# Folding the projections of one cross-attention layer, and reading three expert numbers with one load

## The chip, the cores and the metric

The kernel runs on one core of a Trainium2 chip. The metric is the device time of one execution in microseconds (us). Three executions of the kernel before took 2220.18, 2222.42 and 2231.65 us; the median is 2222.42 us.

## The reference, cut to what matters

Four layers, each a gated cross-attention followed by eight experts of which every token uses two. `x` and `ctx` hold 8 batches of 256 tokens with 256 channels, in float32. Layer 2 is the one whose attention is changed. It has one head of 256 channels, so its scores are scaled by 1/16:

```python
xn = layer_norm(x)                       # layer 2
q = xn @ Wq.T + bq
k = ctx @ Wk.T + bk
v = ctx @ Wv.T + bv
p = softmax(q @ k.T * 0.0625)            # 256 x 256 in each batch
x = x + tanh(gate) * ((p @ v) @ Wout.T + bout)
x = x + tanh(ffn_gate) * experts(layer_norm(x))   # top 2 of 8
```

## The kernel before, in words

**Attention of layer 2** (`whole_attention`). It works batch by batch, in steps written out by hand: each engine has its own list of jobs and waits for semaphores. TensorE turns (transposes) the context `c` and the normalised `x` of one batch, projects them to `k`, `v` and `q`, makes the scores (`qk`), turns the probabilities (`pT`), weighs the values (`o`) and projects the result out (`y`). Each of `k`, `v`, `q`, `qk`, `o`, `y` is four matmuls of 128 by 128 with 256 columns, which the trace counts as eight; each turn is four transposes of 128 by 128. Step `s` makes the scores of batch `s` and the projections of batch `s + 1`.

The results go through two rings of four PSUM banks, `s` and `t`. ScalarE empties the banks of the `s` ring (copies of `cT`, `kT`, `xT`, `oT`, `qT` with its bias, and the exponentials), VectorE those of the `t` ring (the values with their bias row at L1772, the turned probabilities at L1824, the result at L1780 and L1785). In between VectorE adds what the experts of layer 1 gave (`vector_combine`, L588), normalises (L234), and prepares the routing of layer 2: its groups of batches are (0, 2), (2, 4), (4, 6), (6, 7) and (7, 8). For each but the last, `vector_choose` (L434 to L485) picks two experts per token and `vector_slots` gives each token its place in the expert's list. GpSimd gathers layer 1's results during the first steps. SyncE loads contexts and, a step each, 2 MB of expert weights.

Lines of the profile: L1596 turns `c` and `x`, L1606 makes `k` (reading `a_cT`) and `q` (reading `a_xT`), L1615 `v`, L1624 the scores, L1633 `pT`, L1642 `o`, L1651 `y`. L343 and L350 are the router's turn and logits.

**Experts of layers 1 and 2** (`routed_layer`). 39 tiles of 128 rows are worked through two at a time in a loop (`each_pair`). Tile `j` turns the next rows (L2105), multiplies with the first matrices of its own expert (L2135), then with the second matrix for the rows of tile `j - 1` (L2111), and turns its hidden rows (L2147). The expert's number comes from a table in SBUF, which TensorE's sequencer reads into a register (L2116). It reads the numbers of `j` and of `j - 1` anew in each tile, behind `turn_rows` and ahead of L2135:

```python
                    turn_rows(1 - u)
                    first = isinstance(i, int) and i + u == 0
                    e = expert_of(j)
                    e_before = None if first else expert_of(j - 1)
                    pe.wait_ge(h_done, CREDIT + HD * j)
```

Of the kernel before, what the change touches and what calls it, by code (L numbers as in the profile page):

```python
# [18 lines left out]
P = 128  # L19
BATCH = 8  # L20
# [112 lines left out]
class Prefetch:  # L133


    def __init__(self, nc, kept, layer, w, ctx_in):
# [26 lines left out]
        if cfg is None or cfg.bias:  # L163
            place("bq", (query_width // P,), w["bq"])
            place("bv", (heads_width,), w["bv"].partition_broadcast(P))
# [1271 lines left out]
WHOLE_S_KINDS = ("x", "c", "qk", "q", "k", "o", "f_turn")  # L1437


def whole_attention(nc, kept, ctx_in, w, pre, next_weights, head, route):  # L1440
# [4 lines left out]
    RS, RT = 4, 4  # L1445

    before, after = defaultdict(list), defaultdict(list)
    for e in range(1, BATCH):
        after[e - 2] += [("newest_x", e, 0), ("x_ask", e, 0)]
    for b in range(BATCH):  # L1450
        after[b + 1].append(("f_ask", b, 0))
        before[b + 2].append(("f_normed", b, 0))
        after[b + 2] += [("f_turn", b, 0), ("f_logits", b, 0)]
    for k, (b0, b1) in enumerate(route.choose_groups[:-1]):
        after[b1 + 1].append(("f_exp", b0, k))
        before[b1 + 2].append(("f_choose", b0, k))
        after[b1 + 2].append(("f_count", b0, k))
    STEPS = max(max(after), BATCH) + 1
# [3 lines left out]
    def number(kind, e, n):  # L1462
        if kind in WHOLE_S_KINDS:
            s_at[kind, e, n] = len(s_at)
        elif kind in ("y", "pT", "v", "f_logits", "f_count"):
            t_at[kind, e, n] = len(t_at)

    for kind in ("c", "k", "v", "x", "q"):
        number(kind, 0, 0)
    for s in range(STEPS):  # L1470
        if s + 1 < BATCH:
            number("c", s + 1, 0)
        if 0 < s <= BATCH:
            number("y", s - 1, 0)
        if s < BATCH:
            number("qk", s, 0)
        if s + 1 < BATCH:
            number("k", s + 1, 0)
            number("x", s + 1, 0)
        if s < BATCH:  # L1480
            number("pT", s, 0)
        if s + 1 < BATCH:
            number("v", s + 1, 0)
            number("q", s + 1, 0)
        if s < BATCH:
            number("o", s, 0)
        for kind, e, n in after[s]:
            number(kind, e, n)

    ctx = ExitStack()  # L1490
    with ctx:
# [13 lines left out]
        bqs = sb("bqs", [P, DK])  # L1505
# [3 lines left out]
        cT = sb("cT", [P, DK, SEQ])  # L1509
# [24 lines left out]
        def s_bank(n):  # L1534
            return s_ring[n % RS]
# [1525 lines left out]
```

## Time and profile before

| | |
|---|---|
| Median of three executions | 2222.42 us |
| The profiled execution: its time, its span | 2220.56 us, 2218.8 us |
| TensorE busy with matmuls | 1967.6 us (89%) |
| VectorE, ScalarE, GpSimd busy | 1222.3, 718.0, 224.2 us |
| Loop of layer 1's experts | about 820 to 1077 us |
| Attention of layer 2 on TensorE | 1079.0 to 1283.4 us |
| Last routing of layer 2, then the loop of its experts | 1283.4, 1308.5 to 1628 us |

The span begins at the first instruction of the profile, and all times are counted from there. "PEclk" is the share of TensorE's full clock that was granted: 1.00 is 2.4 GHz, 0.50 is 1.2 GHz. A matmul's busy time in the timeline reaches from its start to the end of the last of its group, so groups overlap by about 0.2 us; the distance of two starts is what a group costs.

### The profile page before, as it was taken

To read this page: it belongs to the slowest core of one execution; us is meant where nothing else is said; L and a number is where in the kernel's file an instruction comes from. 1 tells how busy PE (TensorE), PEld (TensorE's weight loads), DVE (VectorE), ACT (ScalarE), POOL (GpSimd) and SP (SyncE) were. 2 spreads that over 40 slices of the span, in tenths; PEclk is the share of its full clock that TensorE was granted. 3 is DMA by queue.
4 is the path that set the end of the run, shared out by engine and by line. 5 is a ranking of instruction groups with operands and counts; after the bars stand their busy time and mean duration, and the time that the engine had idled before them with its cause. 6 is when DMAs were issued, how large, how long until landed. Compare 5 with 4: busy or idle time off the path is not lost. (4 is left out here: it accounts for less than half of the span.)

```text
span 2218.8 us, 30950 instructions
## 1 busy us (share of the span) xinstructions
PE 1967.6 (89%) x9735; PEld 1317.0 (59%) x9736; DVE 1222.3 (55%) x3291; ACT 718.0 (32%) x1601; POOL 224.2 (10%) x237
## 2 busy tenths in 40 slices
PE   7999878789987999999767649999979999999999
PEld 5666555557755655555456527777755566655665
DVE  5888675557767423333246544444436776677553
ACT  5666442555543110000133311111124444333211
POOL 1100211021011200000411120000021111000000
PEclk9999889999999999999888669999999999999999
DMA  7733003321201311111442243333321110000001
GB/s 207 234 118 130 20 11 105 112 68 58 68 24 48 105 48 40 40 40 40 147 142 90 90 142 116 115 115 115 115 81 31 35 31 25 15 11 29 15 1 38
DMA packets 145523, 167.34 MB, mean 75 GB/s; under 512 B 15225, under 2 KB 124802, under 8 KB 145410
## 3 DMA queue, kind: packets, MB, share of 16 engines
q1 hardware_dynamic: 136658, 144.62, 20.7%
q0 software_dynamic: 8192, 20.98, 2.9%
q8 instruction: 67, 1.10, 0.2%
q14 instruction: 46, 0.38, 0.1%
q10 hardware_dynamic: 560, 0.27, 0.0%
HBM read 111.03 MB, written 50.59 MB: 73 GB/s over the span
## 5 line engine op out<-in xcount | busy, mean ns | idle before, releaser
L2135 PE MATMUL r_bank<-r_w,r_xgT 128*128 x624 | 288.9, 606 | 16.2 <-issue 15.0
L2111 PE MATMUL r_bank<-r_w,r_hT 128*128 x936 | 214.9, 379 | 1.9 <-DVE r_hT L2292 1.9
L2111 PEld LDWEIGHTS r_bank<-r_w,r_hT 128*128 128x128 f32 x936 | 177.7, 190 | 58.9 <-issue 38.7
L1403 DVE COPY a_probsT<-a_t 128x512 f32<-128x512 f32 x320 | 205.2, 682 | 6.7 <-PE a_t L1045 3.9
L1045 PEld LDWEIGHTS a_t<-kept_ident,a_probs 128*128 128x128 f32 x1280 | 142.5, 145 | 107.1 <-issue 70.7
L1045 PE MATMUL a_t<-kept_ident,a_probs 128*128 128x128 f32 x1280 | 183.3, 287 | 25.1 <-DVE a_probsT L1403 24.9
L2135 PEld LDWEIGHTS r_bank<-r_w,r_xgT 128*128 128x128 f32 x624 | 113.8, 192 | 140.6 <-issue 140.6
L1029 PE MATMUL a_s<-a_kT,a_qT 32*128 32x256 f32 (+2 forms) x1024 | 183.5, 466 | 10.8 <-ACT a_probs L1183 4.6
L1060 PE MATMUL a_o_bank<-a_probsT,a_v 128*64 128x256 f32 (+1 forms) x1280 | 172.4, 402 | 8.8 <-ACT a_o_raw L1205 7.2
L2186 ACT ACTIVATE r_h<-r_bank 128x512 f32<-128x512 f32 x78 | 46.6, 597 | 288.2 <-DVE r_bank L2282 288.2
L1177 ACT ACTIVATE a_probs<-a_s,a_negmax 128x512 f32<-128x512 f32 x128 | 86.9, 683 | 145.0 <-DVE a_negmax L1382 143.1
L1187 ACT ACTIVATE a_probs<-a_s,a_negmax 128x256 f32<-128x256 f32 x256 | 102.3, 473 | 95.9 <-DVE a_negmax L1386 95.6
L1386 DVE CUSTOM_DVE_ANT_0 a_s<-a_s,a_mask_bias 128x256 f32<-128x256 f32 x256 | 101.2, 457 | 51.6 <-PE a_s L1029 33.9
L1029 PEld LDWEIGHTS a_s<-a_kT,a_qT 32*128 32x128 f32 (+1 forms) x1024 | 86.9, 188 | 64.3 <-issue 38.3
L1060 PEld LDWEIGHTS a_o_bank<-a_probsT,a_v 128*64 128x64 f32 (+1 forms) x1280 | 76.5, 130 | 65.9 <-issue 35.4
L969 PE MATMUL a_s<-a_xT,kept_weights 128*128 128x256 f32 x448 | 106.3, 390 | 0.0
L2861 DVE SCALAR_TENSOR_TENSOR kept_x<-d_y,d_gate,kept_x 128x256 f32<-128x256 f32 x144 | 64.3, 483 | 71.7 <-PE d_y L2788 71.7
L1382 DVE TENSOR_REDUCE a_negmax<-a_s 128x1 f32<-128x512 f32 x128 | 82.3, 684 | 31.9 <-PE a_s L1029 31.1
L2188 ACT ACTIVATE r_silu<-r_bank 128x512 f32<-128x512 f32 x39 | 23.3, 597 | 234.9 <-PE r_bank L2135 234.9
L2287 DVE TENSOR_TENSOR r_h<-r_silu,r_bank 128x512 f32<-128x512 f32 x39 | 26.8, 688 | 130.0 <-PE r_bank L2135 130.0
L969 PEld LDWEIGHTS a_s<-a_xT,kept_weights 128*128 128x128 f32 x448 | 84.4, 194 | 20.8 <-issue 5.3
L556 POOL DMA_INDIRECT slots_in<-f_xn,f_slot x64 | 62.6, 978 | 318.1 <-DVE f_slot L500 301.0
(278 smaller groups left out, 3124.9 us busy)
## 6 DMA issues: line engine op xcount, KB each, us to landing
slots_in<-a_zeros SPq DMA_DIRECT2D x8, 2048.0 KB
r_w<-in_f_w SPq DMA_DIRECT2D x16, 1024.0 KB
r_w<-in_f_w SPq DMA_DIRECT2D x24, 512.0 KB
f_xT<-in_f_b SPq DMA_DIRECT2D x21, 512.0 KB, 3.7
r_xg<-slots_in SPq DMA_DIRECT2D x82, 128.0 KB, 2.0
f_xn<-in_f_b SPq DMA_DIRECT2D x20, 512.0 KB, 3.7
slots_out<-r_y SPq DMA_DIRECT2D x78, 128.0 KB, 1.7
half_in<-a_zeros SPq DMA_DIRECT2D x8, 1024.0 KB, 10.3
```

The source lines that it names most:

```text
L969: last = nc.tensor.matmul(out, weight[:, k, c * P:(c + 1) * P], src[:, k, :], start=(k == 0), stop=(k == DK - 1))
L1029: last = nc.tensor.matmul(out, qT[rows, e % 2, m, c, t * P:(t + 1) * P], kT[rows, e % 2, c, :], start=True, stop=True)
L1045: last = nc.tensor.transpose(bank[:, n * P:(n + 1) * P], src, ident[:, :])
L1060: last = nc.tensor.matmul(o_bank[g * R:(g + 1) * R, 0:SEQ], v[:, e % 2, kt, h, :], probsT[:, half, i, kt, :], start=(kt == 0), stop=(kt == ...
L1177: last = nc.scalar.activation(probs[:, g % PROBS, i, :], bank[:, :], ACT.Exp, bias=negmax[:, g % 4, i, 0:1], accum_out=sums[:, e % 2, t_on ...
L1187: last = nc.scalar.activation(probs[:, g % PROBS, i, cols], bank[:, cols], ACT.Exp, bias=negmax[:, g % 4, i, t:t + 1], scale=-1.0)
L1382: ins = nc.vector.tensor_reduce(negmax[:, g % 4, i, 0:1], s_bank(n)[:, :], AX_X, ALU.max, negate=True)
L1386: ins = nc.vector.tensor_tensor_reduce(out=cols, in0=cols, in1=mask_bias[:, b % 2, t, :], scale=-1.0, scalar=3e38, op0=ALU.add, op1=ALU.mi ...
L1403: nc.vector.tensor_copy(dst, t_bank(n)[:, :].rearrange("p (k n) -> p k n", k=KT)).then_inc(t_free, 1)
L2111: last = nc.tensor.matmul(d_bank[:, 0:D], hT[u][:, m, :], resident.second[:, bass.ds(e, 1), m, :], start=(m == 0), stop=(m == M - 1))
L2135: last = nc.tensor.matmul(b_banks[c][:, :], xgT[u][:, k, :], weight[:, bass.ds(e, 1), k, cols], start=(k == 0), stop=(k == DK - 1))
L2861: nc.vector.scalar_tensor_tensor(out=kept.x[:, tile, :], in0=y_bank[t][:, 0:D], scalar=gate[:, tile, e:e + 1], in1=kept.x[:, tile, :], op0 ...
```

## The change

In the attention of layer 2 two pairs of matrices are multiplied with each other once, at the start: `Wq` with `Wk` to `w_scores`, and `Wv` with `Wo` to `w_values`, the latter scaled by tanh of the gate. After that the query is multiplied with the turned context itself, so the projection `k` goes, and weighing the values gives the layer's result, so the projection `y` goes. The biases fold too, in seven small matmuls, into `q_shift` and the row `y_shift`, which VectorE adds when it takes the values out of PSUM. The turned probabilities go to ScalarE; the rings are now five and three banks; `cT` and the values have two buffers. The order of jobs is rewritten: `x` is normalised two batches ahead, the count of a group comes a step later, and `vector_choose` stands at the end of a step instead of ahead of `finish`.

In `routed_layer` one load per pair reads three expert numbers (`j - 1`, `j`, `j + 1`), at the head of the pair.

```diff
     LAYER = 2
     SCALE = 0.0625
-    RS, RT = 4, 4
+    RS, RT = 5, 3
...
+    def first_jobs(s):
+        context = [("c", s + 1), ("x", s + 1)] if s + 1 < BATCH else []
+        scores = [("qk", s)] if s < BATCH else []
+        return scores + context if s == 0 else context + scores
+
+    def second_jobs(s):
+        return ([("v", s + 1), ("q", s + 1)] if s + 1 < BATCH else []) + ([("pT", s)] if s < BATCH else [])
...
             def weigh(e):
-                pe.wait_ge(t_free, max(t_at["pT", e, 0], t_at["v", e, 0]) + 1)
-                bank = s_turn("o", e)
+                taken("pT", e)
+                pe.wait_ge(t_free, t_at["v", e] + 1)
+                bank = t_turn("y", e)
...
-            front("c", 0)
+            turn("c", 0)
             pe.wait_ge(pre.landed, pre.total)
-            project("k", 0)
+            fold("fold_qk", wq, wk)
+            fold("fold_vo", wv, wo)
+            fold_biases()
+            pe.wait_ge(folded, 1)
             values(0)
-            front("x", 0)
-            project("q", 0)
+            turn("x", 0)
+            queries(0)
...
             for s in range(STEPS):
-                if s + 1 < BATCH:
-                    front("c", s + 1)
-                if 0 < s <= BATCH:
-                    project_out(s - 1)
-                if s < BATCH:
-                    scores(s)
...
+                for kind, e in first_jobs(s):
+                    work(kind, e)
+                for k in counts[s]:
+                    route.tensor_count(pe, t_turn("f_count", k), k).then_inc(t_full, 1)
+                for kind, e in second_jobs(s):
+                    work(kind, e)
...
+            def fold_out():
+                act.wait_ge(s_full, s_at["fold_bias", 0] + 1)
+                nc.scalar.copy(w_scores, halves(s_bank("fold_qk", 0)[:, :])).then_inc(s_free, 1)
+                nc.scalar.activation(w_values, halves(s_bank("fold_vo", 0)[:, :]), ACT.Copy,
+                                     scale=tanh_g[:, LAYER:LAYER + 1]).then_inc(s_free, 1)
...
             def finish(e):
+                dve.wait_ge(s_free, s_at["qk", e] + 1)
                 step(nc.vector.reciprocal(rsums[:, :], sums[:, e % 2, :]))
                 bank = full("y", e)
                 for t in range(TB):
-                    part = bank[:, t * D:(t + 1) * D]
-                    last = nc.vector.scalar_tensor_tensor(out=part, in0=part, scalar=rsums[:, t:t + 1],
-                                                          in1=bo[:, :], op0=ALU.mult, op1=ALU.add)
-                step(last)
-                for t in range(TB):
                     tile = e * TB + t
                     last = nc.vector.scalar_tensor_tensor(out=kept.x[:, tile, :], in0=bank[:, t * D:(t + 1) * D],
-                                                          scalar=tanh_g[:, LAYER:LAYER + 1],
-                                                          in1=kept.x[:, tile, :], op0=ALU.mult, op1=ALU.add)
...
+                                                          scalar=rsums[:, t:t + 1], in1=kept.x[:, tile, :],
+                                                          op0=ALU.mult, op1=ALU.add)
...
-            def expert_of(j):
-                return nc.tensor.value_load(table[0:1, bass.ds(j, 1)], min_val=0, max_val=E - 1)
+            def experts_of(j, n):
+                _, experts = nc.values_load_multi_w_load_instructions(
+                    table[0:1, bass.ds(j, n)], engines=[mybir.EngineType.PE], min_val=0, max_val=E - 1,
+                    skip_runtime_bounds_check_because=CLAMPED)
+                return list(experts)
...
             def body(i, tiles):
+                if isinstance(i, int) and i == 0:
+                    experts = [None] + experts_of(0, tiles)
+                else:
+                    experts = experts_of(2 * i - 1, tiles + 1)
                 for u in range(tiles):
...
-                    e = expert_of(j)
-                    e_before = None if first else expert_of(j - 1)
+                    e_before, e = experts[u:u + 2]
```

What this moves is seen in the order in which each engine's instructions stand. First TensorE in the attention of layer 2, one step in the middle (step 3, from the turn of batch 4's context `a_c_raw`). The program before has eleven groups there, in which `x4` is four matmul instructions:

```order
1097 L1596 MATMUL a_s<-kept_ident,a_c_raw 128x128 x4
1098 L1651 MATMUL a_t<-kept_weights 128x256 x4
1099 L1624 MATMUL a_s<-a_kT,a_qT 128x256 x4
1100 L1606 MATMUL a_s<-a_cT,kept_weights 128x256 x4
1101 L1596 MATMUL a_s<-kept_ident,a_xn 128x128 x4
1102 L1633 MATMUL a_t<-kept_ident,a_probs 128x128 x4
1103 L1615 MATMUL a_t<-kept_weights,a_cT 128x256 x4
1104 L1606 MATMUL a_s<-a_xT,kept_weights 128x256 x4
1105 L1642 MATMUL a_s<-kept_weights,a_v 128x256 x4
1106 L343 MATMUL a_s<-kept_ident,f_xn 128x128 x4
1107 L350 MATMUL a_t<-f_router,f_xT 128x8 x4
```

The changed program at the same place (its L1605 turns, L1653 makes scores, L1635 `v`, L1644 `q`, L1662 `pT`, L1672 weighs, L346 and L353 are the router's):

```order
1079 L1605 MATMUL a_s<-kept_ident,a_c_raw 128x128 x4
1080 L1605 MATMUL a_s<-kept_ident,a_xn 128x128 x4
1081 L1653 MATMUL a_s<-a_cT,a_qT 128x256 x4
1082 L1635 MATMUL a_t<-kept_weights,a_cT 128x256 x4
1083 L1644 MATMUL a_s<-a_xT,kept_weights 128x256 x4
1084 L1662 MATMUL a_s<-kept_ident,a_probs 128x128 x4
1085 L346 MATMUL a_s<-kept_ident,f_xn 128x128 x4
1086 L1672 MATMUL a_t<-kept_weights 128x256 x4
1087 L353 MATMUL a_t<-f_router,f_xT 128x8 x4
```

The rows of `y` (L1651) and of `k` (L1606 with `a_cT`) are gone; the turn of `x` stands right behind that of `c`, and the router's turn stands between `pT` and the weighing.

Second VectorE, where the first group's choice ends (end of step 4 in the changed program: L488 is the choice's last instruction, L234 and L237 the normalisation of batch 6, L1805 to L1816 `finish` of batch 4):

```order
1438 L479 TENSOR_TENSOR f_picked<-f_hot,f_gate_rows 128x32 x2
1439 L482 TENSOR_REDUCE f_raw_gates<-f_picked 128x4 x2
1440 L488 TENSOR_SCALAR kept_gates<-f_raw_gates,kept_tanh_g 128x2x4
1441 L234 RECIPROCAL a_rstd<-a_rstd 128x2
1442 L237 TENSOR_SCALAR a_xn<-kept_x,a_moments,a_rstd 128x256 x2
1443 L1805 RECIPROCAL a_rsums<-a_sums 128x2
1444 L1809 SCALAR_TENSOR_TENSOR kept_x<-a_t,a_rsums,kept_x 128x256 x2
1445 L1816 BN_STATS kept_x_stats<-kept_x 128x6 x2
1446 L406 COPY f_score<-a_t 128x16
1447 L215 BN_AGGR f_moments<-kept_x_stats 128x2 x2
```

In the program before, the choice stood between the two normalisations and `finish`, ahead of the copy of the turned probabilities; now the normalisation of `x`, `finish` and the next maximum stand behind it.

Third TensorE at the head of a pair in the loop of layer 1's experts (`r_xg` are the rows, `r_w` the matrices; ISA rows are register and wait instructions). Before:

```order
976 L1963 UNCONDITIONAL_BRANCH
977 L1963 ISA
978 L2125 ISA
979 L2105 MATMUL r_bank<-kept_ident,r_xg 128x128 x2
980 L2116 ISA
981 L2116 TENSOR_LOAD f_table
982 L2116 ISA x3
983 L2116 TENSOR_LOAD f_table
984 L2116 ISA x2
985 L2135 ISA
986 L2135 MATMUL r_bank<-r_w,r_xgT 128x512
```

And in the changed program:

```order
972 L1991 UNCONDITIONAL_BRANCH
973 L1991 ISA
974 L2144 TENSOR_LOAD f_table
975 L2159 ISA
976 L2160 REGISTER_ALU
977 L2133 MATMUL r_bank<-kept_ident,r_xg 128x128 x2
978 L2169 ISA
979 L2169 MATMUL r_bank<-r_w,r_xgT 128x512
```

The two loads between the turn and the first matmul are gone here and in the second tile of the pair; one load stands ahead of the turn.

## Rows read from the trace of the kernel before

**Rows 1.** Page: engine, busy us, share of the span, instructions.
```profile
PE 1967.6 (89%) x9735; PEld 1317.0 (59%) x9736; DVE 1222.3 (55%) x3291; ACT 718.0 (32%) x1601; POOL 224.2 (10%) x237
```

**Rows 2.** Windows: stretch, us, busy us (instructions) by engine, PEclk, DMA share, GB/s.
```profile
1079.00:1100.60 21.60, 11.67 (x37) 8.66 (x37) 7.37 (x22) 4.35 (x9) 16.02 (x17) 0.69 0.61 201
1100.60:1124.10 23.50, 6.89 (x32) 5.22 (x32) 1.50 (x4) 3.65 (x10) 14.96 (x16) 0.72 0.59 196
1124.10:1258.80 134.70, 107.05 (x470) 88.87 (x471) 75.13 (x255) 50.44 (x101) 15.75 (x16) 0.83 0.35 118
1142.20:1158.30 16.10, 13.59 (x73) 11.49 (x72) 10.51 (x33) 9.46 (x18) 0.00 (x0) 1.00 0.42 147
1189.50:1206.60 17.10, 11.22 (x36) 9.19 (x37) 8.67 (x31) 4.51 (x7) 2.00 (x2) 0.50 0.14 51
1258.80:1283.40 24.60, 12.42 (x48) 10.10 (x46) 17.37 (x90) 8.33 (x12) 5.83 (x6) 0.50 0.09 33
1283.40:1308.50 25.10, 0.24 (x3) 0.16 (x3) 11.30 (x56) 1.50 (x2) 9.81 (x10) 0.50 0.67 216
```

**Rows 3.** Waits of PE, 1079 to 1308 us: total, times, longest.
```profile
PE a_s L1642 <- DVE kept_weights L1824: 14.5, 3, 6.1
```

**Rows 4.** Timeline of PE in a step at full clock; start, us, work, [idle before].
```profile
1144.91 1.89 PE L1624 MATMUL a_s<-a_kT,a_qT 128*128 128x256 f32 x8
1146.63 1.89 PE L1606 MATMUL a_s<-a_cT,kept_weights 128*128 128x256 f32 x8
1157.42 1.03 PE L350 MATMUL a_t<-f_router,f_xT 128*128 128x8 f32 x8 [2.27 <-issue]
```

**Rows 5.** Timelines of PE and ACT around the longest wait.
```profile
1106.96 1.89 PE L1615 MATMUL a_t<-kept_weights,a_cT 128*128 128x256 f32 x8
1124.69 3.66 PE L1606 MATMUL a_s<-a_xT,kept_weights 128*128 128x256 f32 x8 [15.84 <-ACT a_xT L1711]
...
1124.05 0.59 ACT L1711 COPY a_xT<-a_s 128x512 f32<-128x512 f32 x1 [6.42 <-DMA r_w_raw<-in_f_w]
```

**Rows 6.** Groups by line, DVE and ACT, 1079 to 1308: count, busy, mean ns.
```profile
L588 DVE SCALAR_TENSOR_TENSOR kept_x<-r_w,kept_gates,kept_x 128x256 f32<-128x256 f32 x32 | 14.0, 480 | 3.3 <-DMA r_w<-slots_out,kept_y_slot 3.1
L1780 DVE SCALAR_TENSOR_TENSOR a_t<-a_t,a_rsums,kept_weights 128x256 f32<-128x256 f32 x16 | 7.1, 488 | 0.3
L234 DVE TENSOR_SCALAR a_xn<-kept_x,a_moments,a_rstd 128x256 f32<-128x256 f32 x16 | 5.9, 409 | 0.3
L1824 DVE COPY kept_weights<-a_t 128x512 f32<-128x512 f32 x8 | 5.5, 692 | 18.4 <-remote 18.1
...
L225 ACT ACT_TABLE_LOAD x10 | 12.8, 1283 | 0.2
L1711 ACT COPY a_xT<-a_s 128x512 f32<-128x512 f32 x8 | 4.7, 586 | 8.6 <-DMA r_w_raw<-in_f_w 6.4 <-issue 2.2
```

**Rows 7.** Timeline of DVE: the first choice's first and last instruction.
```profile
1183.71 0.06 DVE L434 MEMSET f_cum<- 128x4 uint32 x1
...
1189.74 0.23 DVE L485 TENSOR_SCALAR kept_gates<-f_raw_gates,kept_tanh_g 128x8 f32<-128x8 f32 x1
```

**Rows 8.** Timeline of PE in layer 1's loop: three tiles' first matmuls.
```profile
951.44 3.69 PE L2135 MATMUL r_bank<-r_w,r_xgT 128*128 x8 [0.66 <-issue]
957.69 3.69 PE L2135 MATMUL r_bank<-r_w,r_xgT 128*128 x8 [0.18 <-issue]
964.42 1.98 PE L2135 MATMUL r_bank<-r_w,r_xgT 128*128 x4 [0.65 <-issue]
```

**Rows 9.** Lines of the table loads: count, duration in ns min/median/max.
```profile
L2116 PEldq TENSOR_LOAD <-f_table x156: 294/301/318, 819.9 to 1620.3; - x156
L2469 PEldq TENSOR_LOAD <-f_table x20: 530/550/799, 380.8 to 427.2; - x20
```

**Rows 10.** Windows of layer 1's and layer 2's loop, columns as in rows 2.
```profile
835.00:1073.00 238.00, 224.06 (x811) 135.40 (x811) 74.66 (x147) 22.10 (x37) 0.00 (x0) 1.00 0.13 41
1308.00:1628.00 320.00, 315.90 (x1328) 219.86 (x1328) 131.07 (x234) 46.58 (x78) 0.00 (x0) 0.99 0.36 112
```

More of the change, by code:

```diff
@@ L1458, in whole_attention, with turn_step @@
-    STEPS = max(max(after), BATCH) + 1
-    s_at, t_at = {}, {}
[L1462 to L1469, printed above, removed]
-    for s in range(STEPS):
+    RS, RT = 5, 3
+    GROUPS = route.choose_groups[:-1]
+    STEPS = BATCH + 3
+    def turn_step(b):
+        return min(b + 2, BATCH)
@@ L1487, in whole_attention @@
-        for kind, e, n in after[s]:
-            number(kind, e, n)
+            number(t_at, "y", s)
+        for b in turns[s]:
+            number(t_at, "f_logits", b)
+        for k in last_counts[s]:
+            number(t_at, "f_count", k)
     ctx = ExitStack()
@@ L1565, in _ @@
             kept.clear_retired()
-            for k in range(len(route.choose_groups) - 1):
+            for k in range(len(GROUPS)):
                 route.pool_scatter(pool, k)
@@ L1700, in halves @@
+                return s_bank(kind, e)
             def halves(a):
@@ L1807, in _ @@
             norm.ask(step, 1, 2)
+            norm_x(1)
             for s in range(STEPS):
+                if 0 < s <= BATCH:
+                    finish(s - 1)
+                if s > 0:
+                    for b in turns[s - 1]:
+                        route.vector_logits(dve, step, full("f_logits", b), b)
+                        dve.sem_inc(t_free, 1)
+                if 0 < s <= BATCH:
+                    route.norm.ask(step, s - 1, s)
                 if s < BATCH:
                     take_max(s)
-                if s + 1 < BATCH:
-                    norm_x(s + 1)
@@ L1813, in _ @@
-                for kind, e, n in before[s]:
-                    if kind == "f_normed":
-                        route.vector_normed(dve, step, e)
-                        continue
-                    if n == 0:
-                        dve.wait_ge(route.consts_in, 16 * len(route.consts))
-                    route.vector_choose(dve, step, n)
-                if 0 < s <= BATCH:
-                    finish(s - 1)
-                if s < BATCH:
-                    bank = full("pT", s)
-                    nc.vector.tensor_copy(probsT[:, :, :], bank[:, :].rearrange("p (k n) -> p k n", k=TB)).then_inc(t_free, 1)
+                for b in turns[s][:1]:
+                    route.vector_normed(dve, step, b)
@@ L1842 @@
+                for k, (b0, b1) in enumerate(GROUPS):
+                    if b1 + 2 == s:
+                        if k == 0:
+                            dve.wait_ge(route.consts_in, 16 * len(route.consts))
+                        route.vector_choose(dve, step, k)
+                for b in turns[s][1:]:
+                    route.vector_normed(dve, step, b)
+                if s + 2 < BATCH:
+                    norm_x(s + 2)
 class Resident:
@@ L1904, in routed_layer @@
     COUNT_AT = D
+    CLAMPED = "the table is clamped to its last entry when it is made"
     ctx = ExitStack()
```

310 lines of the change are left out of this document (156 added, 154 removed).

## The prediction, made before the changed kernel ran

> **What bounds the kernel now.** I read the page first: TensorE is busy for 89% of the span [rows 1], so over the whole kernel its work is the bound. That average hides the two places that the change touches. So next came the windows of the attention of layer 2 [rows 2]: from 1079.0 to 1283.4 us TensorE is busy for 138.0 of 204.4 us (11.67 + 6.89 + 107.05 + 12.42), and the granted clock is between 0.50 and 0.83 of full speed in these four stretches. Here the bound is the hand-over between engines. The waits and the timeline name the largest pieces: 15.84 us ahead of the query's projection [rows 5], and 14.5 us in three waits of L1642 for VectorE's copy of the turned probabilities, which stood behind `vector_choose` [rows 3, 7]. The clock comes on top: behind one of these waits (1189.5 to 1206.6 us) it was 0.50, its lower level of 1.2 GHz, for 17.1 us on end [rows 2].
>
> The loop of layer 1's experts is another matter: TensorE is busy for 224.06 of 238 us at full clock, VectorE for 74.66 [rows 10]. What is left between tiles is the sequencer: the first matmul of a tile waits 0.66 and 0.18 us in turn for its own issue [rows 8].
>
> **Part one: what a step of the attention costs afterwards.** At full clock a group of eight matmuls costs 1.72 us (starts at 1144.91 and 1146.63 [rows 4]). A turn has a quarter of the columns, so about 0.43; the router's logits at most 1.03. Before, a step has six groups (v, q, qk, k, o, y), four turns and the logits: about 13.0, and the best complete step lasts 16.1 with 13.59 busy [rows 2]. Afterwards it has four groups (qk, v, q, weighing): 6.88 + 1.72 + 0.95 = 9.55.
>
> What isn't hidden: weighing waits for the turned probabilities, which ScalarE now copies behind the query's bank. Two banks at 0.59 [rows 6] are 1.17, and TensorE has only two turns (0.86) to fill that. With hand-overs I choose 1.05 for the gap (0.6 to 1.5 would do), so 10.6 for a step.
>
> Does VectorE keep up? In that best step it is busy for 10.51 us [rows 2]. It loses one pair of multiply-adds (2 x 0.488) and the copy (0.69) [rows 6]: 8.85, plus the pauses between dependent instructions, which I put at 1.5 to 2. It just keeps up; with `x` normalised two batches ahead nothing waits for it in steps 1 to 4. ScalarE's table loads (1.28 each [rows 6], two a step, as Exp is preloaded) lie at the end of its step, behind the router's copy.
>
> **Where the choice goes.** `vector_choose` takes 6.26 us (1183.71 to 1189.97 [rows 7]). It no longer holds up the copy of the probabilities, which goes to another engine. But what is late next is the normalisation of batch 6 and `finish` of batch 4, which stand behind the choice. VectorE has about 1 us to spare, so the turn of `x` for batch 6 is some 5.2 us late, in step 5, and TensorE's own queue behind that turn with it. Behind a wait of this size the clock fell before; four us of the work at 0.50 cost 2 more. The second choice stands at the end of step 6, where no batch is left to normalise; it delays the maximum of the last scores, and I take 11 instead of 10.6 for step 7.
>
> **The prologue.** The fold adds two groups and seven small matmuls to TensorE, and four copies to ScalarE (about 1.8 by 0.59 a bank), and takes one group away. TensorE is busy for 11.67 of 21.6 us there [rows 2], waiting for the gathered results of layer 1, so the fold has some 10 us of cover and needs 4 to 8, the latter at half clock. VectorE takes the first values behind the first additions instead of ahead: 0.5 us on the path. Without that cover the fold would cost up to 8.
>
> **The wait of 15.84 us.** The trace gives ScalarE's copies as its cause, but those were themselves idle until 1124.05 although the matmuls that they wait for were issued before 1109 [rows 5]; the stretch has GpSimd's gathers (14.96 us busy) and transfers at 196 GB/s [rows 2]. I can't name the mechanism. The change moves neither the gathers nor the loads, so I let it return at the same time: step 0 is held until 1124.1.
>
> **The sum of part one**, by the windows of rows 2. Until 1100.6: +0.5. Until 1124.1: 0. From 1124.1 to the end of the last weighing, 134.7 before: the rest of step 0 is two groups at half clock or near it, a turn, a copy, a weighing and hand-overs (8.4); four steps of 10.6; step 5 with 10.6 + 5.2 + 2; step 6 with 10.6; step 7 with 11: 90.2, so -44.5. The tail of 24.6 loses the copy of `o`, the projection `y` and a pair of multiply-adds (0.59 + 1.8 + 0.98): -3.4. The 25.1 until layer 2's loop stay. In all -47.4.
>
> **Part two: one load of three numbers.** One load takes 0.301 us, the load of two in layer 0's loop 0.550 [rows 9]; by that step three take about 0.80. No row shows three; if the load were paid per instruction, 0.30, and three single ones 0.90 are the other end. I choose 0.80, since a second value cost nearly a second load. Before, a pair of tiles lasts 12.98 us (951.44 to 964.42 [rows 8]): at the rate seen above [rows 4] a tile's matmuls are 3.44 (eight of 512 columns) + 1.72 (eight of 256) + 0.65 (six turns of 128) = 5.8 us, 11.6 for the pair, so about 1.4 us go to the sequencer. Of the four loads (1.2) with their register instructions the turn covers a part. Afterwards the second tile has none, and the one at the head of the pair starts while TensorE still works off the turn of the hidden rows. I take 0.8 us a pair; 1.2 would be nearly all of the gap, 0.55 if the load at the head shows. The loop makes 19 pairs: -15 (-11 to -22). Layer 2's loop has TensorE busy for 315.90 of 320 us [rows 10]: its loads hide under a tile's longer queue of matmuls, 0.
>
> The Trainium skill, page "DMA: Bandwidth & Descriptors", section "Latency and other measured facts", states a floor of about 600 ns for a `tensor_load`. By that a pair would drop from four times 0.6 to 0.6, an estimate of 1.8 us or 34 us for the loop. The trace has single loads at 0.301 us, so I keep to the rows.
>
> **The forecast**: 2220.56 - 47.4 - 15 = 2158 for an execution like the profiled one. The median of before is 1.9 us above that execution, so 2160.
>
> **The rivals.**
> *The long wait does not return.* For: no instruction of the program explains it, and folding changes what is in flight. Then step 0 ends about 11.5 us after 1101.1 (8.2 of work, the gap of 1.05, 2.2 for half clock) instead of at 1132.5: 19.9 less, 2140. Against: the gathers and loads that surround it are untouched.
> *Only TensorE's own work is saved.* Seven steps lose two groups each (24 us), the tail 3.4, the loop 15, and the waits find new places: 2180. For: in a chain of four engines the removed wait often turns up elsewhere, and the choice does. Against: the copy no longer stands behind the choice.
> *The load at the pair's head shows in full*, and the loop gains nothing: 2175. For: the turn now stands behind it. Against: it begins while earlier matmuls run.
> *Slower, by the clock.* If the gap ahead of each weighing is enough for the clock to stay at 0.50, a step is 2 x 9.55 + 1.05 = 20.2, and seven of them add 67: 2227. For: 17.1 us at 0.50 in one row [rows 2]. Against: that followed a wait of 6.1 [rows 3], and the best step, with a pause of 2.27 [rows 4], was granted 1.00. It decides from some 9 us a step more than I reckon.
>
> **How the numbers follow.** I give the forecast 0.46, the wait that does not return 0.24, work alone 0.16, a loop without gain 0.07, the clock 0.05 and something unforeseen 0.02. The range has to take in the second case (2140, with the loop's upper end 2133) and the third (2180): 2132 to 2186. The bound for "same" is 0.5%, 11 us, about what can be told from no change: faster 0.93, same 0.03, slower 0.04.
>
> **What would show it.** Starts of the context's turns 10 to 11 us apart in steps 1 to 4, at a clock of 0.9 or more; one wait of about 5 us ahead of a turn of `x`, for L237, in step 5; the attention ending near 1236 (1216 without the long wait) and layer 2's loop starting 25 us later; pairs of layer 1's loop near 12.2 us with no issue wait in the second tile; layer 2's tiles unchanged. I am wrong if VectorE runs behind from step 1 on (then each step is 12 or more and ends in its waits), if ScalarE's table loads come ahead of a copy that TensorE needs, or if idle time of more than 2 us appears in every step.

## The result, and the profile after

The changed kernel takes 2166.76 us (median of eight executions, 2165.02 to 2173.19), against 2222.03 us for the kernel before beside it. The ratio is 0.9749 (95% interval 0.9730 to 0.9768), 55 us less. Its profiled execution took 2166.13 us with a span of 2164.4 us, 54.4 less than the span of before.

Where the 54.4 us came from is read best by stage. The marks are the first turn of each loop and of each attention on TensorE, so each column is the time from one mark to the next:

| us | until layer 1's loop | layer 1's loop | attention of layer 2, its last routing | layer 2's loop | the rest | span |
|---|---|---|---|---|---|---|
| before | 818.8 | 260.2 | 229.6 | 322.9 | 587.3 | 2218.8 |
| changed | 822.5 | 240.3 | 191.8 | 319.9 | 589.9 | 2164.4 |
| difference | +3.7 | -19.9 | -37.8 | -3.0 | +2.6 | -54.4 |

The first and the last column hold nothing that was changed. Over the profiles shown below they lie between 815.6 and 824.8 and between 587.1 and 602.3 us, so 6 us there tell nothing.

The first row of the page shows TensorE still at 89% of a shorter span, as in [rows 1]; that share alone would have hidden everything:

```profile
PE 1931.2 (89%) x9637; PEld 1293.5 (60%) x9638; DVE 1212.9 (56%) x3268; ACT 714.8 (33%) x1605; POOL 223.6 (10%) x237
```

The windows of the changed kernel, cut where those of [rows 2] were cut (until the first scores could start; the long waits; until the end of the last weighing; the tail; the last routing), and below them layer 1's loop. Columns are the stretch, its us, the busy us of PE and PEld (TensorE's matmuls and weight loads), DVE (VectorE), ACT (ScalarE) and POOL (GpSimd), the granted clock, the DMA share and GB/s:

```profile
1062.80:1083.80 21.00, 15.67 (x54) 11.37 (x54) 7.40 (x23) 4.26 (x8) 15.53 (x16) 0.68 0.63 206
1083.80:1110.60 26.80, 5.46 (x16) 4.27 (x16) 1.59 (x4) 3.93 (x11) 15.25 (x16) 0.63 0.32 93
1110.60:1204.60 94.00, 76.51 (x381) 65.28 (x382) 64.68 (x237) 49.51 (x107) 10.85 (x11) 0.89 0.53 185
1204.60:1232.00 27.40, 7.14 (x37) 6.04 (x35) 15.69 (x84) 5.71 (x10) 9.79 (x11) 0.54 0.14 49
1232.00:1254.60 22.60, 0.24 (x3) 0.16 (x4) 11.17 (x55) 1.50 (x2) 10.66 (x11) 0.50 0.69 233
822.50:1062.80 240.30, 231.97 (x861) 142.04 (x861) 80.68 (x157) 23.28 (x39) 0.00 (x0) 1.00 0.16 49
```

The prediction put these five stretches at 22.1, 23.5, 90.2, 21.2 and 25.1 us, 182.1 in all; they are 21.0, 26.8, 94.0, 27.4 and 22.6, 191.8. The stretch of the long waits has 5.46 us of TensorE's work in 26.8.

The steps themselves, in TensorE's timeline: each row is the weighing of one batch, from the first (batch 0) to the last (batch 7), and three rows between them show what TensorE waited for in steps 5, 6 and 7: the turn of `x` for batch 6, the router's turn and the turn of the last probabilities:

```profile
1117.82 1.99 PE L1672 MATMUL a_t<-a_v,kept_weights 128*128 128x256 f32 x8 [0.97 <-ACT kept_weights L1726]
1127.55 1.99 PE L1672 MATMUL a_t<-kept_weights 128*128 128x256 f32 x8 [0.97 <-ACT kept_weights L1726]
1137.28 1.99 PE L1672 MATMUL a_t<-a_v,kept_weights 128*128 128x256 f32 x8 [0.53 <-ACT kept_weights L1726]
1147.58 1.99 PE L1672 MATMUL a_t<-kept_weights 128*128 128x256 f32 x8 [0.53 <-ACT kept_weights L1726]
1157.88 1.99 PE L1672 MATMUL a_t<-a_v,kept_weights 128*128 128x256 f32 x8 [0.53 <-ACT kept_weights L1726]
1165.81 1.11 PE L1605 MATMUL a_s<-kept_ident,a_xn 128*128 128x128 f32 x4 [4.65 <-DVE a_xn L237]
1174.95 1.99 PE L1672 MATMUL a_t<-kept_weights 128*128 128x256 f32 x8 [0.53 <-ACT kept_weights L1726]
1189.10 1.08 PE L346 MATMUL a_s<-kept_ident,f_xn 128*128 128x128 f32 x4 [3.88 <-DVE f_xn L237]
1189.98 3.55 PE L1672 MATMUL a_t<-a_v,kept_weights 128*128 128x256 f32 x8
1200.22 1.12 PE L1662 MATMUL a_s<-kept_ident,a_probs 128*128 128x128 f32 x4 [4.03 <-ACT a_probs L1733]
1202.01 2.75 PE L1672 MATMUL a_t<-kept_weights 128*128 128x256 f32 x8
```

Steps 1 to 4 last 9.73, 9.73, 10.30 and 10.30 us, with one gap of 0.97 or 0.53 ahead of each weighing. Steps 5, 6 and 7 last 17.07, 15.03 and 12.03. No weighing waits long any more, as three did at L1642 for VectorE's copy (14.5 us [rows 3]). But TensorE now waits 4.65, 3.88 and 4.03 us at other places, 12.56 in all.

The long waits are back. TensorE's timeline at the start of the attention:

```profile
1080.01 3.78 PE L1644 MATMUL a_s<-a_xT,kept_weights 128*128 128x256 f32 x8 [0.68 <-issue]
1092.45 3.78 PE L1653 MATMUL a_s<-a_cT,a_qT 128*128 128x256 f32 x8 [8.66 <-ACT a_qT L1722]
1096.02 1.06 PE L1605 MATMUL a_s<-kept_ident,a_c_raw 128*128 128x128 f32 x4
1096.88 1.04 PE L1605 MATMUL a_s<-kept_ident,a_xn 128*128 128x128 f32 x4
1110.64 3.78 PE L1635 MATMUL a_t<-kept_weights,a_cT 128*128 128x256 f32 x8 [12.72 <-ACT a_cT L1726]
```

and VectorE's, with the maximum over the first scores, the one over the scores of step 6, and two normalisations of `f_xn` for the router ("remote": the profile finds no instruction that ended when the release came):

```profile
1108.36 0.69 DVE L1826 TENSOR_REDUCE a_negmax<-a_s 128x2 f32<-128x512 f32 x1 [14.90 <-remote]
...
1182.77 0.69 DVE L1826 TENSOR_REDUCE a_negmax<-a_s 128x2 f32<-128x512 f32 x1 [2.05 <-remote]
...
1188.22 0.74 DVE L237 TENSOR_SCALAR f_xn<-kept_x,f_moments,f_rstd 128x256 f32<-128x256 f32 x2 [4.69 <-DMA slots_in<-f_xn,f_slot]
...
1212.62 0.74 DVE L237 TENSOR_SCALAR f_xn<-kept_x,f_moments,f_rstd 128x256 f32<-128x256 f32 x2 [4.65 <-DMA slots_in<-f_xn,f_slot]
```

The matmuls of the scores start at 1092.45 and cost 3.6 at half clock, yet VectorE gets them at 1108.36. The trace's record of semaphores shows that the release was late and not VectorE: by the profile's model of their ends, the matmuls of the scores and of the two turns ended at 1096.23, 1097.09 and 1097.91, and their releases came together, at 1108.34, 1108.40 and 1108.46. In steps 1 to 4 a release follows its matmul by 0.013 to 0.015 us. In that stretch only gathered rows moved over the DMA queues, at 93 GB/s (the second window). So the releaser that the profile names is at the end of a chain whose first link is a late result of TensorE. In step 6 the same shows on a smaller scale: the scores end at 1180.39 and are released at 1182.74, while GpSimd issues eight indirect scatters (1172.8 to 1182.9). The two rows of `f_xn` are new waits: the buffers of batches 0 to 3 are taken again for batches 4 to 7, and the scatters that read them had not ended.

In the loop of layer 1 the timeline shows two tiles of a pair and the next pair's first row, and the line of the loads their duration (min/median/max):

```profile
955.60 0.44 PE L2133 MATMUL r_bank<-kept_ident,r_xg 128*128 128x128 f32 x2
955.87 3.60 PE L2169 MATMUL r_bank<-r_w,r_xgT 128*128 x8
961.47 0.38 PE L2133 MATMUL r_bank<-kept_ident,r_xg 128*128 128x128 f32 x2
961.68 3.60 PE L2169 MATMUL r_bank<-r_w,r_xgT 128*128 x8
967.58 0.43 PE L2133 MATMUL r_bank<-kept_ident,r_xg 128*128 128x128 f32 x2
```

```profile
L2144 PEldq TENSOR_LOAD <-f_table x42: 311/767/790, 822.5 to 1563.3; - x42
```

A pair now lasts 11.98 us (955.60 to 967.58) where it lasted 12.98 [rows 8], and no row has an issue wait.

### The profile page after: what moved, and what is told of

Same layout as the page of the kernel before. It is cut to its first block and busy times, and to the rows that moved or that the text cites. A ratio compares the mean times of both kernels' runs of the same rounds, so it can differ in the third digit from the quotient of the medians.

```text
span 2164.4 us, 30241 instructions
## 1 busy us (share of the span) xinstructions
PE 1931.2 (89%) x9637; PEld 1293.5 (60%) x9638; DVE 1212.9 (56%) x3268; ACT 714.8 (33%) x1605; POOL 223.6 (10%) x237
## 3 DMA queue, kind: packets, MB, share of 16 engines
q1 hardware_dynamic: 136658, 144.49, 21.2%
## 5 line engine op out<-in xcount | busy, mean ns | idle before, releaser
L2169 PE MATMUL r_bank<-r_w,r_xgT 128*128 x624 | 281.6, 594 | 0.0
L559 POOL DMA_INDIRECT slots_in<-f_xn,f_slot x64 | 62.4, 975 | 282.0 <-DVE f_slot L503 263.7
L1002 PE MATMUL a_t<-kept_weights,a_cT 128*128 128x512 f32 (+1 forms) x192 | 82.8, 569 | 6.3 <-DVE a_probsT L1406 6.3
```

Source lines behind the costliest of these rows:

```text
L1002: last = nc.tensor.matmul(bank[:, i * VW:(i + 1) * VW], src[:, k, (kt % TB) * P:(kt % TB + 1) * P], wv[:, k, :], start=(k == 0), stop=(k = ...
L2169: last = nc.tensor.matmul(b_banks[c][:, :], xgT[u][:, k, :], weight[:, bass.ds(e, 1), k, cols], start=(k == 0), stop=(k == DK - 1))
```

## The experiments

Each ratio is to the kernel before, on the same chip. The stages, measured as in the table above:

| us | until layer 1's loop | layer 1's loop | attention and last routing | layer 2's loop | the rest | ratio (95% interval) |
|---|---|---|---|---|---|---|
| changed | 822.5 | 240.3 | 191.8 | 319.9 | 589.9 | 0.9749 (0.9730 to 0.9768) |
| attention only | 822.3 | 260.0 | 191.4 | 322.0 | 589.8 | 0.9812 (0.9764 to 0.9860) |
| one load only | 822.4 | 240.0 | 233.7 | 321.5 | 602.3 | 0.9932 (0.9908 to 0.9956) |
| gathers spaced | 823.0 | 240.0 | 171.2 | 320.0 | 590.1 | 0.9646 (0.9598 to 0.9695) |
| scatter by batch | 824.8 | 240.0 | 184.8 | 320.4 | 594.6 | 0.9700 (0.9642 to 0.9758) |
| normalise first | 822.8 | 240.4 | 192.4 | 321.2 | 598.3 | 0.9732 (0.9692 to 0.9773) |
| single loads at head | 817.2 | 248.7 | 192.2 | 320.6 | 587.1 | 0.9747 (0.9708 to 0.9786) |
| one load behind turn | 817.6 | 240.2 | 193.2 | 321.3 | 591.0 | 0.9732 (0.9692 to 0.9772) |
| bias by TensorE | 818.3 | 242.5 | 202.7 | 321.2 | 587.9 | 0.9787 (0.9734 to 0.9841) |
| spaced and by batch | 816.7 | 242.1 | 160.6 | 320.4 | 590.5 | 0.9616 (0.9586 to 0.9646) |
| before, gathers spaced | 817.1 | 260.2 | 213.8 | 322.4 | 591.5 | 0.9908 (0.9877 to 0.9940) |
| burst later | 815.6 | 240.5 | 178.1 | 321.5 | 599.1 | 0.9674 (0.9633 to 0.9714) |

**The two parts apart.** The first kernel has the new attention and the old loop, the second the old attention and the new loop, each part taken whole from one of the two kernels.

> The folded attention with the old four loads a pair. If the two parts are independent: layer 1's loop as before (pairs of 12.97 us, attention starting near 1079), the attention as long as in the changed kernel (191.8 us from its first turn to the first matmul of layer 2's loop, 229.5 before), 2222 - 38 = 2184 us. If the place of the code or the moment at which the attention starts matters for the long waits at its beginning (21.4 us now, 15.8 before), those differ and the time lies 5 us or more off 2184.

> The attention as before, one load of three numbers a pair. Independent parts: layer 1's loop 16 us shorter (pairs of 12.1), the long wait of 15.8 us shifted by the same, layer 2's loop unchanged, 2222 - 16 = 2206 us. If the saving of the loop came from the other part: no change, 2222.

The attention alone took 2188.32 us (2187.25 to 2190.81), the load alone 2215.9 (2212.13 to 2223.14). The stages say it more sharply than the times: the loop has 260.0 or 240.0 us and the attention 191.4 or 233.7, each with its own part. The two parts are independent but for 4.1 us: the old attention came out longer beside the new loop (233.7, before 229.6). The times came out 4 and 10 us above the expected 2184 and 2206; against the kernel before on the same chip (median 2229.36) they are 41.0 and 13.5 us less, where 38 and 16 were expected.

**The gathers.** GpSimd gathers 32 times, 128 rows each, in one go; in the changed kernel from 1063.5 to 1103.7 us. The edit spaces them, in the block of GpSimd:

```diff
             for e in range(BATCH):
+                if e > 2:
+                    pool.wait_ge(head.combined, e - 1)
                 head.pool_gather(pool, e)
```

> The changed kernel, but from batch 3 on GpSimd gathers a batch only when the batch two before it has been added, so that the 32 gathers no longer run in one go over the first 42 us of the attention. Theory: while the gathers run, TensorE's results are handed on late. Then the waits of 8.7 us (ahead of the first scores) and 12.7 us (ahead of the second values) shrink to under 3 us together, and the time falls by 14 to 19 to about 2150. Rival 1, the waits come from fetching the instructions of a new part of the program: they stay, 2167 within 2. Rival 2, each gather costs its own delay wherever it runs: the waits reappear in steps 1 to 4, the gain is under 8, 2160 or more.

It took 2151.37 us (2146.05 to 2153.86), and the attention lost 20.6 us. The windows from the first scores to the end of the first weighing, and of steps 1 to 7:

```profile
1084.00:1097.10 13.10, 9.76 (x48) 7.81 (x48) 5.50 (x16) 7.63 (x17) 3.11 (x4) 0.99 0.63 215
1097.10:1183.00 85.90, 70.27 (x354) 59.76 (x353) 60.76 (x226) 46.96 (x101) 24.82 (x26) 0.90 0.59 203
```

The first window is 13.1 us, where the changed kernel needed 26.8 + 9.0, and its clock is 0.99. The other gathers now run in steps 1 to 4 (24.82 us of GpSimd in the second window, against 10.85), which do not get longer. So the fetching of instructions by itself is out as a cause, since TensorE's program is the same, and so is a price for each gather. The first twelve gathers still run in one go, without such waits.

Is it the moment or the run of gathers? The next kernel moves a run: the gathers of batches 4 to 7 start together, when batch 2 has been added.

```diff
+                if e > 2:
+                    pool.wait_ge(head.combined, min(e - 1, 3))
                 head.pool_gather(pool, e)
```

> The changed kernel with the gathers of batches 0 to 3 at once and those of 4 to 7 (16 gathers, 20 us) in one go as soon as batch 2 has been added. If a long run of gathers holds up TensorE's releases wherever it lies: waits of 5 us or more for TensorE's results in the 20 us behind that moment, in steps 1 and 2, which are undisturbed in the changed kernel, and 2155 to 2165. If it is the moment (the first 45 us of this part of the program) and not the run: steps 1 and 2 as now (9.7 us) and the waits at the start as with all gathers spaced or as now, with 2148 to 2152 or 2167.

It took 2153.28 us (2140.88 to 2156.54), the attention 178.1. The waits moved with the run, which lasted from 1087.0 to 1107.2 us here. TensorE's timeline, and VectorE taking the result of that weighing:

```profile
1095.55 0.60 PE L1664 MATMUL a_s<-kept_ident,a_probs 128*128 128x128 f32 x4
1101.87 3.78 PE L1674 MATMUL a_t<-kept_weights 128*128 128x256 f32 x8 [5.73 <-issue]
...
1109.80 0.88 DVE L1811 SCALAR_TENSOR_TENSOR kept_x<-a_t,a_rsums,kept_x 128x256 f32<-128x256 f32 x2 [5.39 <-remote]
```

Step 1 lasts 14.5 us in place of 9.7, from a weighing at 1087.38 to this one, and step 2 lasts 13.7, with the same work on TensorE. The releases in them are up to 4.0 us late, not 12 as with the run of 32. The time came out 2 us below what I expected; the start of the attention was almost free of waits.

And the kernel before, with the same spacing:

> The kernel before, with the gathers spaced in the same way. Theory: the 15.84 us ahead of the query's projection of batch 1 have the same cause as the waits of the changed kernel: they shrink to under 3 us, the attention falls from 229.6 to 212 to 216 us, the time by 13 to 18, to 0.993 of before. Rival: the long wait there has a cause of its own; within 3 us of before.

2201.38 us (2194.02 to 2214.35), the attention 213.8, 15.8 less. The time fell by 21 against the kernel before on the same chip (2222.84), more than the 13 to 18 expected. The stretch that held the wait of 15.84 us [rows 5] is unremarkable now; the query's projection, which it stood ahead of, follows the values without a pause:

```profile
1100.82 1.99 PE L1608 MATMUL a_s<-a_cT,kept_weights 128*128 128x256 f32 x8
...
1103.54 1.89 PE L1617 MATMUL a_t<-kept_weights,a_cT 128*128 128x256 f32 x8
1105.27 1.89 PE L1608 MATMUL a_s<-a_xT,kept_weights 128*128 128x256 f32 x8
```

So the long waits of both kernels have one condition, a long run of gathers; it is shown by breaking up the run, by moving it, and in either kernel. By what path a run holds up the handing on of TensorE's results stays open; no run here shows it. It isn't the amount of data: in the kernel with spaced gathers the queues moved more than twice as much (its first window above, 215 GB/s against 93) without such waits.

**The waits for scatters.** The edit gives each of the batches 0 to 3 a semaphore of its own, so that a buffer is free as soon as the four scatters of its batch have ended:

```diff
-            dve.wait_ge(self.scattered[k % 2], self.rows_sent(k))
...
+                dve.wait_ge(self.sent[b - self.cfg.held], 16 * 2 * TB)
```

> The changed kernel, but the normalised rows of batches 4 to 7 wait for the four scatters of the one batch whose buffer they take, not for the eight of its group. Theory: the missing 10 us of the attention lie mostly in two waits of VectorE for scatters (4.7 us in step 6, 4.65 after the last weighing), since the slots now come a step later. Then both vanish and the time falls by 7 to 9, to 2158 to 2160. Rival: VectorE is late there anyway through the choice, and the time moves by under 3.

2166.9 us (2154.53 to 2170.43): no gain over the changed kernel that the times show, where 7 to 9 us were expected. The stages show one: the attention lost 7.0 us, while the two untouched columns came out 7.0 us longer in this profiled execution than in that of the changed kernel. VectorE's timeline has the two normalisations (batches 4 and 6) without a wait:

```profile
1184.91 0.73 DVE L237 TENSOR_SCALAR f_xn<-kept_x,f_moments,f_rstd 128x256 f32<-128x256 f32 x2
...
1205.72 0.84 DVE L237 TENSOR_SCALAR f_xn<-kept_x,f_moments,f_rstd 128x256 f32<-128x256 f32 x2
```

From the weighing of batch 5 to layer 2's loop it takes 74.8 us (1174.7 to 1249.5), the changed kernel 79.7 (1174.9 to 1254.6). Of the 7.0, 4.9 are thus the scatters'; the rest lies ahead, where the long waits are, which differ by some us from kernel to kernel.

**The place of the choice.** The normalisation is put ahead of it.

```diff
+                if s + 2 < BATCH:
+                    norm_x(s + 2)
                 for k, (b0, b1) in enumerate(GROUPS):
...
-                if s + 2 < BATCH:
-                    norm_x(s + 2)
```

> The changed kernel, with the normalisation of x two batches ahead put before the choice of experts instead of behind it. Theory: VectorE as a whole is late by the choice's 6.3 us, so the wait of 4.65 us ahead of the turn of x in step 5 goes, but the maximum of the next scores is late in its place: the turned probabilities of batch 5 start some 2 us earlier than now (9.0 us behind the start of batch 5's router logits being taken) and the time falls by 1 to 3, to about 2165. Rival: what matters is that TensorE's queue stood behind the turn of x; then 4.65 us and the half clock behind them are saved, 6 to 7 us, to 2160.

2167.6 us (2161.99 to 2176.88), the attention 192.4: no gain, less than either expectation. TensorE's timeline in step 5, with the turn of `x`, the count of the first group and the values:

```profile
1161.28 0.60 PE L1605 MATMUL a_s<-kept_ident,a_xn 128*128 128x128 f32 x4
...
1165.77 0.18 PE L362 MATMUL a_t<-f_hot,kept_below 128*128 128x32 bf16 x1 [2.16 <-DVE f_cum L466]
...
1168.61 3.75 PE L1635 MATMUL a_t<-kept_weights,a_cT 128*128 128x256 f32 x8 [2.64 <-DVEq L1813]
```

The wait of 4.65 us ahead of the turn is gone, and 2.16 + 2.64 = 4.80 stand behind it: for the count, which needs the choice, and for a bank that VectorE frees after it. VectorE as a whole is late by the choice, and the order only decides where TensorE meets that.

**The loads.** First single loads at the head of the pair, then the one load behind the turn:

```diff
-                    experts = experts_of(2 * i - 1, tiles + 1)
+                    experts = [experts_of(2 * i - 1 + n, 1)[0] for n in (0, 1, 1, 2)[:2 * tiles]]
+                    experts = experts[:2] + experts[3:]
```

```diff
-                    experts = experts_of(2 * i - 1, tiles + 1)
...
                     turn_rows(1 - u)
                     first = isinstance(i, int) and i + u == 0
+                    if u == 0:
+                        experts = [None] + experts_of(0, tiles) if first else experts_of(2 * i - 1, tiles + 1)
```

> The changed kernel, with four single loads (1.2 us) in place of the one load of three numbers (0.77 us), all at the head of the pair, ahead of the turn. If the place is what saved: pairs of 11.98 us as now, 2167. If the number of loads saved: the 0.43 us more show, as well as the register instructions behind each load, pairs near 12.5 us, 2174 to 2178.

> The changed kernel, with its one load of three numbers put where the loads stood before, between the first turn of the pair and its first matmul. If the number of loads saved: pairs of 11.98 us as now, 2167. If the place matters: the load shows ahead of the first matmul of the pair as 0.3 to 0.7 us of issue, pairs of 12.3 to 12.7 us, 2173 to 2180.

The first edit asks for four loads, but one of the four results is not used, and the trace has only three loads a pair. Both loops together have 116, that is 58 each: three in each of 18 pairs, and four outside these. So the expectation, which reckons with four, is answered for three. The loads of this kernel, and a line of the kernel before that bears on the reading:

```profile
L2144 PEldq TENSOR_LOAD <-f_table x116: 295/300/551, 817.2 to 1567.5; - x116
```

```profile
L2116 PEldq SEQ_ASSERT  x156: 18/18/28, 820.5 to 1620.9; - x156
```

The second line is a range check on the number just read, one for each of the 156 loads [rows 9]. The change leaves these checks out, and so do both kernels here.

With three single loads the loop takes 248.7 us, with one load in either place 240.2 to 240.3. The whole times (2168.98, 2165.96 to 2170.71, and 2164.34, 2163.66 to 2169.64) don't tell them apart from the changed kernel, since the untouched stages vary as much; the pairs do. First the kernel with single loads, whose head shows as issue, then the one with its load behind the turn:

```profile
942.97 0.41 PE L2133 MATMUL r_bank<-kept_ident,r_xg 128*128 128x128 f32 x2 [0.60 <-issue]
...
955.43 0.41 PE L2133 MATMUL r_bank<-kept_ident,r_xg 128*128 128x128 f32 x2 [0.63 <-issue]
```

```profile
944.98 0.38 PE L2133 MATMUL r_bank<-kept_ident,r_xg 128*128 128x128 f32 x2
...
956.89 0.38 PE L2133 MATMUL r_bank<-kept_ident,r_xg 128*128 128x128 f32 x2
```

Pairs of 12.46 and 11.91 us. The place of the one load of three numbers does not matter. The number of loads does: 0.48 us a pair between three loads and one at the head (12.46 and 11.98), 8.4 us in the loop. The other 0.52 a pair, between 12.98 before and 12.46, go with three things at once: the fourth load, the range check behind each load, and the place of two loads in each tile. No run tells these apart.

**The bias on TensorE.** One matmul of `ones` with the row is added for each tile, and VectorE copies.

```diff
+                    last = nc.tensor.matmul(bank[:, t * D:(t + 1) * D], ones[:, :], y_shift[0:1, :], start=False, stop=True)
...
-                nc.vector.tensor_tensor(v[e % 2][:, :, :], bank[:, :].rearrange("p (t d) -> p t d", t=TB),
-                                        y_shift[:, :].unsqueeze(1).to_broadcast([P, TB, D]), ALU.add).then_inc(t_free, 1)
+                nc.vector.tensor_copy(v[e % 2][:, :, :], bank[:, :].rearrange("p (t d) -> p t d", t=TB)).then_inc(t_free, 1)
```

> The changed kernel, with the values' bias row added by TensorE, as one matmul of a row of ones with the row for each tile of the values, and a copy on VectorE in place of its addition (same size, 0.69 us). Theory: in steps 1 to 4 TensorE is the bound, with one gap of 0.5 to 1.0 us a step that starts behind other work: four more passes of 256 columns at 0.215 us make each step 0.86 us longer, eight steps 7 us, 2174. Rival: the addition is hidden in the gaps or behind VectorE, 2167 within 2.

2177.65 us (2167.3 to 2185.68); the interval of its ratio overlaps that of the changed kernel, so the times alone decide nothing. The attention takes 202.7, 10.9 more than in the changed kernel, of which 6.3 lie behind the start of the first weighing and the rest ahead of it, where the long waits are. Steps 1 to 4 are 1.64 or 1.65 us longer each. So TensorE is the bound there, but my price of 0.86 a step was about half of what it is. Its timeline in step 1 has the matmul with the bias at 0.62 us from its start to the next one's, not 0.43:

```profile
1136.43 1.03 PE L1635 MATMUL a_t<-kept_weights,a_cT 128*128 128x256 f32 x4
1137.39 0.69 PE L1637 MATMUL a_t<-a_y_shift,a_ones 1*128 1x256 f32 x2
1138.01 1.13 PE L1635 MATMUL a_t<-kept_weights,a_cT 128*128 128x256 f32 x4
1139.07 0.69 PE L1637 MATMUL a_t<-a_y_shift,a_ones 1*128 1x256 f32 x2
1139.70 1.99 PE L1645 MATMUL a_s<-a_xT,kept_weights 128*128 128x256 f32 x8
```

and the two matmuls over 128 rows ahead of it take 0.96 or 1.06 instead of 0.86: the values last 3.27 us (1136.43 to 1139.70) instead of 1.72, 1.55 more.

**Both improvements together**, the spaced gathers and the scatters by batch:

> The changed kernel with both: gathers spaced from batch 3 on, and the wait for scatters batch by batch. If the two effects are independent: the attention from its first turn to layer 2's loop lasts 171.2 - (4 to 7) = 164 to 167 us (191.8 now), and the time is 2143 to 2148. If the two waits take each other's place: 2150 as with the gathers alone.

2134.6 us (2132.03 to 2138.93), a ratio of 0.9616 to the kernel before: the fastest version. The attention takes 160.6 us, less than the two gains together would give (191.8 - 20.6 - 7.0 = 164.2), and the time is below the expected 2143 to 2148: the gains do not take each other's place. Its windows, from the first weighing's end on:

```profile
1092.00:1173.70 81.70, 67.15 (x357) 57.79 (x355) 60.89 (x227) 46.44 (x101) 24.68 (x27) 0.92 0.61 212
1173.70:1219.40 45.70, 7.26 (x39) 6.11 (x40) 26.75 (x139) 6.74 (x12) 20.35 (x21) 0.53 0.44 146
```

The 81.7 us of its steps 1 to 7 are what the prediction had for them (81.8), but in part by luck: by the starts of the weighings steps 1 to 4 take 40.1 us where 42.4 were forecast, and steps 5 to 7 take 40.2 where 39.4 were.

## Why the prediction was right

The forecast was 2160 with a range of 2132 to 2186; measured 2166.76. The attention saved by the mechanism that was forecast and the loop at least in part, but several steps of the sum missed. By its steps:

- *A step costs 10.6 us.* It costs 9.73 to 10.30 in steps 1 to 4. The gap ahead of the weighing was chosen as 1.05 and is 0.97, or 0.53 where the router's turn fills it. VectorE kept up in these steps. The bias on TensorE shows that TensorE is the bound there.
- *The choice is paid in step 5.* One wait of 4.65 us for L237, as forecast at 5.2, and a step of 17.07 (17.8).
- *Step 6 costs 10.6.* It cost 15.03, and this is one of the two main misses. The count of a group comes a step later, so its slots and scatters do too, and the normalisation that takes a batch's buffer again waited 4.69 us for them. The change moves the count, and the prediction gave that move no price: a step that is moved takes its DMAs along, and the next to want their source is late. Without this wait (scatter by batch) the step still took 12.96. What is left fits the late release of the scores during the eight scatters (VectorE's maximum waits 2.05 us for it in the changed kernel), but no run takes that away.
- *Step 7 costs 11.* It cost 12.03. The second choice delays the maximum of the last scores, as forecast, but TensorE waited 4.03 us for the probabilities behind it.
- *The tail loses 3.4 us.* It grew by 2.8, for the same reason: 4.65 us for the scatters of the second group. With batch-wise semaphores both waits were gone; that gave 4.9 us in the changed kernel and 9.7 once the gathers were spaced too (from the end of the first weighing to layer 2's loop 137.1 us, then 127.4). The stretch behind it was 2.5 shorter than carried over.
- *The long wait returns.* It did, as 8.66 + 12.72 us. The stretch was 3.3 us longer than before. The reason to keep it, that the change leaves the gathers where they are, held, though the mechanism was not known. The price of the rival in which it does not return was good too: 19.9 us reckoned, and the attention lost 20.6 once the gathers were spaced. The condition of the wait, the run of gathers, could have been tried before, from the row with GpSimd busy for 14.96 of 23.5 us [rows 2].
- *The fold is covered.* The prologue took 21.0 us, 0.6 less than before instead of 0.5 more.
- *One load saves 15 us in layer 1's loop.* It saved 19.9, inside the bounds of 11 to 22. The load was reckoned at 0.80 and takes 0.767, and none of it shows; the pair lost 1.0 us in place of 0.8. The prediction gave the saving to the loads and their register instructions; of the 19.9, 8.4 are shown to be the number of loads, and the other 11.5 (260.2 to 248.7) are not split between the fourth load, the range checks and the place.
- *A floor of 600 ns for a load.* The Trainium skill's floor of about 600 ns for a `tensor_load` (page "DMA: Bandwidth & Descriptors", section "Latency and other measured facts") does not hold here: one number takes 0.301 us, two take 0.550 [rows 9]. The prediction was right to keep to the rows.
- *Layer 2's loop gains nothing.* It was 3.0 us shorter. With the old loads it took 322.0 to 322.9, with one load 319.9 to 321.5, so 1 to 2 us may be real; it is not shown.

One reading of the kernel before was too broad: of the three waits of L1642 [rows 3] two stood behind a choice, the third (2.55 us, ahead of the last weighing) did not.

Of the rivals, that of the removed work alone (2180) was off: TensorE's idle time in the stretch of the steps fell too, from 27.6 us (134.7 - 107.05 [rows 2]) to 17.5 (94.0 - 76.51). The clock did not stay low: 0.89 in the stretch of the steps, against 0.83 [rows 2].

In sum layer 1's loop gave 4.9 us more than forecast and layer 2's 3.0, the attention 9.6 less, and the untouched stages of the profiled executions took 6.3 back: 54.4 where 62.4 were forecast. Misses of either sign partly cancel here, so that the whole lies so near the forecast is in part luck.

## What to carry to other kernels

When work is moved to a later step, follow the transfers that it issues to whoever next writes their source: the wait shows up there, far from the edit. A wait whose releaser was itself idle is not explained by that releaser's name; go back to the first result that was handed on late, and ask what else ran at that time. Count in the trace what an edit made of the program: a kernel written with four loads ran three. Read small gains from the stage that was edited: times of the whole kernel hid a loop that was 8 us longer.

## What was not expected of the hardware

Runs of indirect gathers by GpSimd, about 1.26 us apart, held up the handing on of TensorE's results, in both places where the run was put: by up to 12 us with 32 gathers in one go (the scores of the changed kernel, ended at 1096.23 and released at 1108.34), by up to 4 us with 16. Twelve in one go, followed by runs of four with pauses between them, did not. With eight indirect scatters in one go the scores of step 6 were released 2.35 us late. The reason is open.

A matmul over a single row (1 by 128 with 256 columns) cost 0.62 us where one over 128 rows costs 0.43 (1.72 for four), and the two matmuls ahead of it together took 0.1 or 0.2 us more (0.96 or 1.06 in place of 0.86).
